# Delta-rule steps placed inside the projection blocks, filters one block later, and a shorter last inverse level

### What does this kernel compute?

```python
q = silu(causal_dwconv(h @ W_q, conv_w_q))   # 4 taps per channel; k and v likewise
beta = sigmoid(h @ W_b)
# delta rule, 4 heads of 256, chunks: att = inverse of a unit triangular matrix
u = att @ v; w = att @ kb
def step(S, xs):                              # one chunk after the other
    local = where(strict, 0.0, q_i @ k_i.T)
    u_adj = u_i - w_i @ S
    o_i = q_i @ S + local @ u_adj
    return S + k_i.T @ u_adj, o_i
# fir_s (3 taps), fir_l (31 taps) over v; gate_in = [h, fir_s, fir_l, delta_out]
hid = gelu(gate_in @ W_fuse1); p = floors and softmax of hid @ W_fuse2
o = rmsnorm(mix of fir_s, fir_l, delta_out, v) @ W_o
x = x + o
# feed-forward on layernorm(x): silu(x @ gate) * (x @ up), then @ down,
# with activations rounded to 8-bit steps and ternary weights
```

### Which lines change?

1. The steps are put at even distances in matmuls over the 512 of the gate and up projections: one every 11.6 matmuls, so inside blocks too. A step inside a block is handled by ScalarE and VectorE before they empty that block, one behind the block's last matmul after it.
2. The 4-tap filter of a block is done two blocks behind its projection, with three buffers in place of two; the turns of k and one mix move with it.
3. In step 11, the last level of the inverse, the product for A and its addition into A are left out; only B, the transpose, is completed. Nothing reads A after that: its space is overwritten with a scaled B.

```diff
-    qcb = [at(f"qcb{i}", db + 11 + 1.25 * i, QP) for i in range(2)]
+    qcb = [at(f"qcb{i}", db + 11 + 1.25 * i, QP) for i in range(3)]
...
-    MIX_AT = (4, 8, 11, 14)
+    MIX_AT = (4, 8, 12, 14)
...
-        for c in range(len(PROJ) + 1):
+        for c in range(len(PROJ) + 2):
...
-            if c in (3, 5, 7, 9):
-                pe_k_turn(e, w, t, (c - 3) // 2)
+            if c in (5, 7, 9, 11):
+                pe_k_turn(e, w, t, (c - 5) // 2)
...
-            if c:
-                pi, m = PROJ[c - 1]
-                b = ("D2", "D3")[(c - 1) % 2]
+            if c >= 2:
+                pi, m = PROJ[c - 2]
+                b = ("D2", "D3")[c % 2]
                 sl = ring_get(w, t - 1, "cv", pi)
-                w.wait_ge(*s["qcb"].at(t, c - 1))
+                w.wait_ge(*s["qcb"].at(t, c - 2))
...
         elif st in (9, 11):
             need("da", st - 1)
             need("da", 7)
-            mm(Y, "B", "Yt")
+            if st == 9:
+                mm(Y, "B", "Yt")
             mm(Z, "Yt", "B")
...
-            got(Y)
-            for r0, r1, c0 in paste:
+            if st == 9:
+                got(Y)
+                for r0, r1, c0 in paste:
...
-        done = 0
+        at = [((i + 1) * 8 * len(UP) // len(steps) - 1, st) for i, st in enumerate(steps)]
         for n, unit in enumerate(UP):
-            upto = (n + 1) * len(steps) // len(UP)
-            yield unit, steps[done:upto]
-            done = upto
+            yield unit, [(p - 8 * n, st) for p, st in at if p // 8 == n]
...
             for k in range(8):
                 i = e.matmul(ps[b][:, :], yqf[it % 2][:, k * 512 + t2 * 128:k * 512 + t2 * 128 + 128],
                              sl[:, k * 512:(k + 1) * 512], start=(k == 0), stop=(k == 7))
-            i.then_inc(*s["full" + b].mark("ff" + gu, it, f, t2))
-            for st in now:
-                pe_step(e, w, *st)
+                if k == 7:
+                    i.then_inc(*s["full" + b].mark("ff" + gu, it, f, t2))
+                for p, st in now:
+                    if p == k:
+                        pe_step(e, w, *st)
...
     def dve_up(e, w, it, steps):
         for n, ((f, gu, t2), now) in enumerate(with_steps(steps)):
+            for p, st in now:
+                if p < 7:
+                    dve_step(e, w, *st)
             if gu == "u":
...
-            for st in now:
-                dve_step(e, w, *st)
+            for p, st in now:
+                if p == 7:
+                    dve_step(e, w, *st)
```

More of the change, by code:

```diff
@@ L613, in pe_proj @@
                 for j in range(4):
-                    i = e.matmul(ps[b][:, :], chunk(sl, m * 4 + j), qcb[(c - 1) % 2][:, j:j + TP],
+                    i = e.matmul(ps[b][:, :], chunk(sl, m * 4 + j), qcb[(c - 2) % 3][:, j:j + TP],
                                  start=(j == 0), stop=(j == 3))
-                i.then_inc(*s["full" + b].mark("conv", t, c - 1))
+                i.then_inc(*s["full" + b].mark("conv", t, c - 2))
     def act_evict(e, w, t, c):
@@ L622, in act_evict @@
         q0 = ((t % 2) * 24 + pi * 8 + m) * 4
-        e.activation(qcb[c % 2][:, 0:3], qtails[:, q0:q0 + 3], AF.Identity, bias=0.0, scale=1.0)
+        e.activation(qcb[c % 3][:, 0:3], qtails[:, q0:q0 + 3], AF.Identity, bias=0.0, scale=1.0)
         w.wait_ge(*s["full" + b].at("proj", t, c))
-        e.activation(qcb[c % 2][:, 3:3 + TP], ps[b][:, :], AF.Identity, bias=0.0, scale=1.0
+        e.activation(qcb[c % 3][:, 3:3 + TP], ps[b][:, :], AF.Identity, bias=0.0, scale=1.0
                      ).then_inc(*s["qcb"].mark("body", t, c))
@@ L890, in dve_delta @@
             paste = {9: ((32, 64, 0), (96, 128, 64)), 11: ((64, 128, 0),)}[st]
-            got(Y)
-            for r0, r1, c0 in paste:
[L893 to L896, removed]
+            if st == 9:
+                got(Y)
+                for r0, r1, c0 in paste:
+                    n = r1 - r0
+                    i = e.tensor_tensor(ap(T["A"], c0, [[128, NC], [1, n]], r0, n), ap(T["A"], c0, [[128, NC], [1, n]], r0, n),
+                                        bass.AP(ps[Y], r0 * 512 + c0, [[512, n], [128, NC], [1, n]]), ALU.add)
+                i.then_inc(*s["free" + Y].mark())
             got(Z)
@@ L1224, in pe_up @@
                              sl[:, k * 512:(k + 1) * 512], start=(k == 0), stop=(k == 7))
-            i.then_inc(*s["full" + b].mark("ff" + gu, it, f, t2))
-            for st in now:
-                pe_step(e, w, *st)
+                if k == 7:
[3 more added lines that the diff above has]
+                        pe_step(e, w, *st)
     def act_up(e, w, it, steps):
         for n, ((f, gu, t2), now) in enumerate(with_steps(steps)):
+            for p, st in now:
+                if p < 7:
+                    act_step(e, w, *st)
             if gu == "g":
@@ L1238, in act_up @@
                 e.drain().then_inc(*s["tslc"].mark(it, f, t2))
-            for st in now:
-                act_step(e, w, *st)
+            for p, st in now:
+                if p == 7:
+                    act_step(e, w, *st)
     def dve_up(e, w, it, steps):
         for n, ((f, gu, t2), now) in enumerate(with_steps(steps)):
+            for p, st in now:
+                if p < 7:
+                    dve_step(e, w, *st)
             if gu == "u":
@@ L1480, in run_act @@
                 act_beta(e, w, t)
-            for c in range(len(PROJ) + 1):
+            for c in range(len(PROJ) + 2):
                 if front and c < len(PROJ):
                     act_evict(e, w, t, c)
-                if front and c:
-                    act_silu(e, w, t, c - 1)
+                if front and c >= 2:
+                    act_silu(e, w, t, c - 2)
                 if back and c == 3:
```

### Where does the old version spend its time?

How to read it: one execution, slowest core, us unless ns; L and a number is a source line. 1 busy time by engine, 2 the same in 40 slices (tenths; PEclk the granted TensorE clock), 3 DMA queues, 4 the chain that set the end, 5 groups by cost and what they waited for, 6 DMA issues and landing times.

```text
span 4663.9 us, 66317 instructions; the slowest of 8 cores (4630.7 to 4663.9 us)
## 1 busy us (share of the span) xinstructions
PE 3942.0 (85%) x22921; PEld 1982.7 (43%) x23343; DVE 1810.5 (39%) x3592; ACT 1712.1 (37%) x3151; POOL 483.5 (10%) x812
## 2 busy tenths in 40 slices
PE   0006899989998999989998999989998999999788
PEld 0002444444445444444444444444444444444344
DVE  6330513561146403562146403561146404560343
ACT  2345415432263315431263315431363316440122
POOL 3860000000000000000000000000000000000000
PEclk6558999999999999999999999999999999999898
DMA  7887665856432253324332353325332353325232
GB/s 233 249 247 175 127 151 129 182 139 179 166 136 100 99 213 127 118 96 181 138 143 100 113 199 117 127 89 188 145 131 96 123 199 122 121 96 181 90 126 91
DMA packets 96648, 674.29 MB, mean 145 GB/s; under 512 B 11590, under 2 KB 11848, under 8 KB 28104
## 3 DMA queue, kind: packets, MB, share of 16 engines
q0 software_dynamic: 74880, 543.79, 37.0%
q1 hardware_dynamic: 21448, 126.23, 8.3%
HBM read 664.29 MB, written 79.17 MB: 159 GB/s over the span
## 4 chain that ended last, share of the span: by engine, by line
PE 63%; DVE 10%; DMA 8%; ACT 6%; DVEq 6%; issue 5%; ACTq 2%; SPq 0%; POOL 0%; POOLq 0%
PE psD L1008 19%; PE psD L1223 12%; PE psD L702 7%; PE psD L596 4%; PE psD L1310 3%; PE psY L1327 2%; PE psD L1139 2%; DMA ring<-s_wd 2%; PE psX L1327 2%; DVE z L1249 2%; PE psD L614 2%; PE psY L208 2%; PE psX L208 2%; DMA s_wg<-qo 1%; DMA s_wu<-qo 1%
## 5 line engine op out<-in xcount | busy, mean ns | idle before, releaser
L1223 PE MATMUL psD<-ring,yqf 128*128 128x512 bf16 x3959 | 929.5, 383 | 11.4 <-ACT yqf L222 1.5
L1223 PEld LDWEIGHTS psD<-ring,yqf 128*128 128x128 bf16 x4096 | 393.8, 99 | 432.1 <-issue 24.1
L702 PE MATMUL psD<-ff,ring 128*128 128x512 bf16 x2105 | 478.9, 380 | 6.8 <-DVE B L901 2.6
L1008 PE MATMUL psD<-ff,ring 128*128 128x512 bf16 x2008 | 460.8, 379 | 2.1
L596 PE MATMUL psD<-h,ring 128*128 128x512 bf16 x1517 | 367.8, 387 | 9.3 <-DMA ring<-w_v 4.4
L1020 ACT ACTIVATE hid<-psD,b1b 128x512 bf16<-128x512 f32 x128 | 88.0, 687 | 733.5 <-PE psD L1008 686.9
L1236 ACT ACTIVATE tslc<-psD,ystat 128x512 bf16<-128x512 f32 x256 | 176.0, 687 | 401.3 <-PE psD L1223 399.9
L702 PEld LDWEIGHTS psD<-ff,ring 128*128 128x128 bf16 x2176 | 209.2, 97 | 244.8 <-issue 7.3
L1008 PEld LDWEIGHTS psD<-ff,ring 128*128 128x128 bf16 x2048 | 200.3, 98 | 241.7
L1249 DVE SCALAR_TENSOR_TENSOR z<-psD,ystat,tslc 128x512 bf16<-128x512 f32 x256 | 191.9, 750 | 231.7 <-PE psD L1223 207.3
L345 PE MATMUL psD<-wqa,onesf 128*1 128x1 f32 x6 | 0.6, 163 | 288.8 <-DVE wqa L387 288.8
(11 more groups left out here) (278 smaller groups left out, 5429.5 us busy)
## 6 DMA issues: line engine op xcount, KB each, us to landing
ring<-s_wf POOLq DMA_DIRECT2D x120, 1024.0 KB, 6.3
ring<-s_fir POOLq DMA_DIRECT2D x71, 1024.0 KB, 5.7
ring<-s_wg POOLq DMA_DIRECT2D x64, 1024.0 KB, 5.1
ring<-s_wu POOLq DMA_DIRECT2D x64, 1024.0 KB, 5.3
ring<-s_wd POOLq DMA_DIRECT2D x64, 1024.0 KB, 6.5
x<-x SPq DMA_DIRECT2D x16, 2048.0 KB, 11.3
ring<-s_cv POOLq DMA_DIRECT2D x24, 1024.0 KB, 6.2
wsl<-w_g SPq DMA_DIRECT2D x8, 2048.0 KB, 30.9
```

The lines of the kernel that those rows point to most:

```text
L702: i = e.matmul(ps[b][:, :], chunk(sl, g % 32), ff[:, m * FW + off:m * FW + off + TP], start=(j in (0, 31)), stop=(j in (30, 33)))
L1008: i = e.matmul(ps[b][:, :], chunk(sl, k), part(k), start=(k == 0), stop=(k == 31))
L1223: i = e.matmul(ps[b][:, :], yqf[it % 2][:, k * 512 + t2 * 128:k * 512 + t2 * 128 + 128], sl[:, k * 512:(k + 1) * 512], start=(k == 0), sto ...
```

### How fast was the old version?

| | us |
|---|---|
| median of 3 runs (lowest to highest) | 4656.51 (4651.87 to 4825.76) |
| profiled execution, its own time | 4665.57 |
| span of its slowest core (core 6) | 4663.9 |
| TensorE, VectorE, ScalarE busy in the span | 3942.0, 1810.5, 1712.1 |
| one turn, gate and up projections with the 44 steps (2429.70 to 2609.90): span | 180.20 |
| the same: TensorE, VectorE, ScalarE busy | 160.85, 118.06, 61.51 |
| one turn, q, k, v projections (2301.00 to 2379.80): span | 78.80 |
| the same: TensorE, VectorE, ScalarE busy | 71.87, 36.28, 58.36 |

### What was predicted before the run?

The prediction took TensorE to set the pace where the change acts, busy 160.85 of 180.20 us in one gate and up stage. It summed 4656.5 - 77 - 25 - 10 + 8 = 4552 us, range 4505 to 4625.

### Faster or slower?

The edit saved 1.7% of the run time.

| | before | after |
|---|---|---|
| median us (lowest to highest) | 4654.19 (4646.7 to 4825.76) | 4572.35 (4565.72 to 4594.33) |
| ratio, 95% interval | 1 | 0.9833 (0.9813 to 0.9854) |
| span of the slowest core of the profiled execution | 4663.9 | 4565.9 |

A forecast was written before the change was run, and what follows sets the result against it.

The forecast's parts named there:

- The main cause: Gate and up stage: TensorE's four waits for delta steps one block behind, 15.8 us a stage, lose 11; 77 us in 7 stages.
- The rival that was named: Up blocks: VectorE frees the two projection banks late, 0.7 us at 44 steps, 216 us; about 4760 us, chance of slower 0.03.
- all new waits: Gate and up stages: ten steps a round lose room and VectorE's queue is shared; 1.1 us a stage, 8 us added.
- The dropped products: Step 11 of the inverse: half of 256 products go, 12 us of TensorE busy time, of which 10 counted as gain.
- The term that failed: 4-tap filter matmuls: one more block of slack removes 25 of the 32.7 us waited for ScalarE's copies.

### Why the prediction held, and the term of it that failed

**The main cause.** The stage of gate and up projections became 11.7 us shorter in each of seven turns (1464.4 to 1382.6 us in sum, mean of the cores), which accounts for the measured gain of 78 us: TensorE now waits less in a delta step for the results of the step before it. In the fifth turn it had waited 15.9 us for four kinds of step that stood one block behind what they needed; after the change, 4.0 us. The prediction read 15.8 us in the turn ahead of it, forecast that 11 of them would go, 77 us in seven turns, and so it came out. The step schedule alone, put into the kernel before, took 4585.0 to 4588.5 us in three of four executions, against 4658.78.

**What the prediction left out of that cause.** It argued by distance alone: one block of 8 matmuls is too short, 11.6 matmuls are enough. The order in which VectorE and ScalarE take things it counted only as a risk, not as part of the gain. Even distances on TensorE alone were worth nothing. With the same distances, but ScalarE and VectorE emptying a block before they take the step inside it, the kernel took 4771.67 us in the median, against 4658.78 before the change. The opposite, steps still behind whole blocks but taken ahead of the block, took 4700.6 and 4717.0 us against 4659.2, also slower. Of the orders tried, only where each engine takes things in the order in which TensorE finishes them (a step inside a block before that block, a step behind it after it) did the distances pay. In the wrong order VectorE stood 1.05 us in front of an unfinished block while a step's products were ready, or held a finished block's bank while it waited for a step (10.8 us of waits for these banks in one turn). The Trainium skill, in "TensorE: Matmul & The Clock Gate", section "Architectural detail: the array is 16× 32×32, not 1× 128×128", says that ScalarE and VectorE work through strict first-in, first-out queues; the trace agrees, with those 1.05 us idle and work at hand.

**The rival that was named.** The prediction's way to be slower was that VectorE would free the two projection banks late, 0.7 us at each of 44 steps. In the changed kernel this wait is 2.8 us in the fifth turn's stage, at 7 places of at most 0.5 us. For all new waits the prediction had 1.1 us a stage, 8 us in seven; they measured 3.7 us (these 2.8, and 0.9 for the state S_f at a round's start), about 26 us in seven. This term was three times too small.

**The dropped products.** In step 11, the last level of the inverse, one of two products and its addition are left out; the prediction counted 10 us of TensorE time for it. Done alone, the shorter step 11 gave a ratio of 0.9951, 15 to 30 us. In one turn TensorE's wait in step 12, which needs the finished inverse, fell by 1.2 us (4.5 to 3.3); the prediction had put this into the distances' 77 us. (The prediction took 0.33 us for the addition that goes, which is a mean over two shapes; the one of step 11 took 0.43 us.) So the two parts do not simply add up: in the stage, distances alone gave 68 us and the shorter step alone 21, together 82.

**The term that failed.** The prediction took 25 of the 32.7 us that the filter matmuls waited for ScalarE's copies as gain from one more block of slack. Done alone, that part made the kernel slower, ratio 1.0026 (1.0008 to 1.0043). The 32.7 us came back as 18.1 us of waits for the filters' banks and 10.9 us for the projections' banks, 29.0 us. The reason is that ScalarE has almost no idle time in the later blocks. In the fifth turn of the kernel before it was busy 23.1 of the 26 us from 2869 to 2895 and waited there for another engine once, 0.9 us: the squares of k and of the mixed output, 0.4 us each with a 0.19 us read of the sum, and two table loads stand between its copies. When the squares of k were left out of the changed kernel, the wait of 11.8 us for the projections' banks vanished, that for the filters' banks fell from 18.1 to 11.8 us, and the projections took 2.1 us a turn less. What the rest would need was not tried. The end of the stage shows the table loads in ScalarE's timeline of the changed kernel, and then the matmul of the filters that waited:

```profile
2823.86 1.28 ACT L1111 ACT_TABLE_LOAD   x1
...
2826.15 0.17 ACT L628 ACTIVATE qtails<-psD 128x3 bf16<-128x3 f32 x1
2826.34 1.28 ACT L639 ACT_TABLE_LOAD   x1
2827.64 0.60 ACT L639 ACTIVATE ff<-psD 128x512 bf16<-128x512 f32 x1
```

```profile
2828.38 1.03 PE L614 MATMUL psD<-qcb,ring 128*128 128x512 bf16 x4 [2.17 <-ACT ff L639]
```

The Trainium skill, in "ScalarE: Activation LUTs", section "What ACT_TABLE_LOAD costs", gives 1283 ns for a table load; the trace's 1.28 us agree. The Trainium skill adds there a drain of about 1380 ns to each switch, which is not in these lines: the load starts 0.02 us after the end of what stands before it, and the activation 1.30 us after the load. That a block of slack would do little could have been read before the change. In the fifth turn of the kernel before, none of the 4.7 us of these waits lay in the first 47.6 us of the projections; all stood in a cluster behind, where ScalarE was busy as said.

The same part also made TensorE wait longer for weights, 20.4 us where it was 7.5; these 12.9 us, against 3.7 us saved on waits for ScalarE, are about what the kernel lost. It is no chance of one execution: for the first loads of the q and v weights TensorE waited 14.3 to 17.6 us on core 6 in all four kernels with this part, and 2.7 to 10.2 us in the four without it. The code suggests why: the buffer that holds the filters of k is free one block later, and the next load into it starts that much later. That this is the reason was not tried by itself.

**The sum.** 4552 us was forecast and 4572.35 measured, 20 us more but inside the range of 4505 to 4625. The gain is 1.7%, so not the outcome that had the higher chance (0.54 for over 2%) but the next one (0.43 for within 2%). The 25 us of the filters that did not come account for it; the other terms, 77 + 10 - 8 = 79 us forecast for the stage with the steps, measured 82. That these two lie so close is in part luck. The new waits were three times as large as forecast, and what made up for it was not forecast: in the fifth turn two smaller waits for steps, 1.1 and 0.6 us, went too, and TensorE spent less time at half clock, as the last section shows.

### What carries over to other kernels?

Where one engine issues a chain of short steps among long blocks, put the steps at even distances inside the blocks, and let each consuming engine take its work in exactly the order in which the producer finishes it; here the same positions with the wrong order cost more than they brought. Before giving a wait more buffers or a longer distance, look at whether its releaser (the engine that ends the wait) has any idle time in that stretch: if it has none, the wait only changes its name, as 32.7 us became 29.0 us here. An estimate for a wait that sums over a stage should be split by where in the stage it stands.

### What was not expected of the hardware?

TensorE's granted clock falls to half (1.2 GHz) for short stretches behind some of its waits, and the kernel with shorter waits had fewer of them. In the trace of before, at the first steps of the fourth turn's stage, step 1 had made TensorE wait 1.66 us; the next 16 matmuls of a projection took 5.30 us, where 16 had taken 3.62 us at the stage's start. Busy times and clock there, and in the matching stretch of after, where that wait was 0.79 us:

```profile
2437.00:2446.00 9.00, 7.18 (x45) 3.59 (x44) 5.33 (x12) 3.06 (x6) 0.53 (x1) 0.81 0.12 35
```

```profile
2384.00:2393.00 9.00, 8.10 (x62) 4.53 (x60) 7.38 (x15) 4.45 (x7) 0.53 (x1) 1.00 0.32 111
```

The clock was 0.81 of full speed (2.4 GHz) in the mean of the first stretch, part of it at half, and 1.00 in the second. From the projections of the first of the seven turns to the last FIR matmul of the seventh the cores spent 57.2 us at half clock in the trace of before and 31.1 us in that of after (means of eight); in the gate and up stages alone 22.2 and 2.1 us. With even distances but blocks emptied first, where the waits grew, these stages had 51.6 us. The figure also differs between executions: with only the filters changed, so with the same steps as before, it was 14.5 us. At half speed the difference of before and after is at most (57.2 - 31.1) / 2 = 13 us of the gain, which the prediction had not counted.
